# A ninth table looked up in blocks 3 and 5 of a recommendation tower, compares that add the partition's number, and an earlier dense part in the last block

## The chip, the cores and the metric

The kernel runs on one core of one Trainium2 chip. The metric is its device time in microseconds: the median over several executions, lower is better.

## The reference

For each of 2048 examples, 26 rows of 128 numbers are looked up, one in each of 26 tables, and stacked with the example's dense vector of 128 to 27 features. The products of every pair of features (351) and the dense vector are the input of three layers: 479 to 512 and 512 to 256, each with bias and relu, and 256 to 1.

```python
e = jnp.stack([tbl_0[ids[:, 0]], ..., tbl_25[ids[:, 25]]], axis=1)
combined = jnp.concatenate([e, r_dense_x[:, None, :]], axis=1)
interact = jnp.einsum('bfd,bgd->bfg', combined, combined)
z = interact[:, TRIU_I, TRIU_J]                     # 351 pairs
h = jnp.concatenate([z, r_dense_x], axis=1)
h = jnp.maximum(h @ W_top1 + b_top1, 0.0)
h = jnp.maximum(h @ W_top2 + b_top2, 0.0)
y = h @ W_top3
```

Nine tables have 1000 rows (features 1, 2, 5, 7, 8, 10, 11, 16, 20), nine 1250, seven 12500, one 125000.

## The kernel before

The examples are cut into 16 tiles of 128, and two tiles make a block, s = 0 to 7 (tile 15 is the second tile of block 7). The unrolled program gives each engine its own list, and semaphores tie them together; each engine works strictly in the order of its list.

**Rows by gather.** Features in GROUPS (18 of them, feature 20 in the second group) come by an indirect DMA that GpSimd (POOL) issues, 128 rows each, one per feature and tile (`gather`, line 417). The rows of a tile lie in one of two buffers, and the gathers for tile t of block s wait until ScalarE has drained that buffer's rows of block s - 1. Feature 9 of the second tile of blocks 2 to 7 comes instead row by row, by DMAs that SyncE (SP) issues, in 24 batches of 32 rows (line 382). TensorE (PE) transposes landed rows into PSUM, four features to a fill (`rows_fill`, line 509; fills 0 to 2, then 3, 4 and 5, each with a landing of its own to wait for), and ScalarE (ACT) copies them into `features`.

**Rows by lookup.** The eight tables in LOOKUPS stay in SBUF, eight chunks of 125 rows, split into a high and a low part. VectorE (DVE) makes one-hot columns: it compares the row numbers of a block, spread over 125 partitions, with each chunk's number (`build`, line 975; short compares over 128 examples, long ones over 256 in block 0). PE multiplies chunk by one-hot (`lookup_part`, line 464): one table of a block takes 16 matmuls of 256 columns, in four parts, and 16 short compares on DVE, eight for each half of its chunks. Three buffers hold halves of one-hots (HOTS). Row numbers are kept in DRAM, and a DMA spreads them for the next block, the first four tables and the last four apart. After each spread DVE adds minus eight times the partition's number, in place (line 966, the shift: two per block from block 1 on).

**A block on PE.** First come the six fills of the first tile, with the layers of the previous block between them, then the first tile's products (gram, eight groups of eight matmuls, line 538), with the lookups of the next block's first four tables between the groups (`gram_beside_lookups`, two parts to a group). The six fills of the second tile follow, and its gram with the other four tables. ACT drains each gram group (line 766). DVE turns and packs the drained products into z (`pack`, lines 982 and 990), which PE transposes for layer 1.

**The startup.** SP loads the eight tables in order, the seventh (k = 6) into `scratch`. ACT copies each to `table_hi`; PE copies that to PSUM; DVE subtracts (`split`, line 1149) and builds block 0's one-hots. Ahead of all that PE runs 28 matmuls on zeros (WARM, line 733). SP then waits for DVE's compares, spreads block 1's row numbers, loads the first layer's weights and begins the batches by row; ahead of batch 2 it loads the second layer's weights, which ACT and DVE split in block 1 (line 1055).

**The last block.** Its first tile (14) and second (15) go through the layers one after the other. After tile 14's gram PE fills groups 0 to 3 of tile 15, then multiplies the dense part of tile 14 (`tile_dense`, line 582), and then that of tile 15, for which it waits for ACT (the drained dense feature) and for DVE (the third layer of block 6, behind `pack` of tile 14).

Of the kernel before, what the change touches and what calls it, by code (L numbers as in the profile page):

```python
# [22 lines left out]
def dlrm_tower(nc, dense, ids, tables, w1, b1, w2, b2, w3, out):  # L23
    fp32, f32r = mybir.dt.float32, mybir.dt.float32r
    fp16, i32, u8 = mybir.dt.float16, mybir.dt.int32, mybir.dt.uint8
    ALU = mybir.AluOpType
    ACT = mybir.ActivationFunctionType

    P = 128
# [34 lines left out]
    SECOND_WEIGHTS = 2  # L64
# [17 lines left out]
    NT = NO + 1  # L82
# [6 lines left out]
    AT = [sum(len(x) for x in LOOKUPS[:g]) for g in range(NL)]  # L89
    WARM = 28  # L90
# [34 lines left out]
    assert sorted(ONEHOT + SLOTS) == list(range(F)) and all(tables[f].shape[0] == ROWS for f in ONEHOT)  # L125
# [13 lines left out]
    with ctx:  # L139
# [10 lines left out]
        ids_rows = sb("ids_rows", [P, SB], fp16)  # L150
        row_ids = sb("row_ids", [SUPER * NT, 2, P], i32)
        rows_by_row = sb("rows_by_row", [P, 2, D], fp32)
        minus_row = sb("minus_row", [P, 1], fp32)
# [3 lines left out]
        zeros = sb("zeros", [P, P], fp16)  # L157
        ident_r = sb("ident_r", [P, P], f32r)
        table_hi = sb("table_hi", [RP, NO, CH, D], f32r)
        table_lo = sb("table_lo", [RP, NO, CH, D], f32r)  # L160
        ids_all = sb("ids_all", [P, NL, 2, SB], fp16)
# [6 lines left out]
        ids_half = slots_flat[0][:, 0:SB // 2].bitcast(fp16).rearrange("p (t k) -> p t k", t=2)[:, :, 0:SUPER * NT]  # L168
        scratch = sb("scratch", [P, RING * SB + 2 * ZC * ZK], fp32)
# [4 lines left out]
        zT_hi = sb("zT_hi", [ZK + 1, ZC, SB], f32r)  # L174
        zT_lo = sb("zT_lo", [ZK + 1, ZC, SB], f32r)
        h1 = sb("h1", [P, N1 // P, SB], f32r)
        h1_lo = sb("h1_lo", [P, N1 // P, SB], f32r)
# [10 lines left out]
        def place(flat, n):  # L188
# [6 lines left out]
                     + [place(scratch[:, RING * SB + 2 * ZC * ZK - CH * D:], 0),  # L195
# [96 lines left out]
        def ids_half_of(half):  # L292
            return ids_all[0:RP, half * NL // 2:(half + 1) * NL // 2].rearrange("p g j c -> p (g j) c")
# [896 lines left out]
```

## Time and profile before

| | |
|---|---|
| time, median of 3 runs | 383.22 us (382.44 to 383.53) |
| the profiled execution | 382.98 us, its span 381.1 us |
| PE matmul busy | 362.8 us (95%), 3020 instructions |
| PE weight loads busy | 350.8 us (92%) |
| VectorE (DVE) | 254.2 us (67%), 1262 instructions |
| ScalarE (ACT) | 237.3 us (62%), 697 instructions |
| GpSimd (POOL) | 270.9 us (71%), 289 instructions |
| TensorE's granted clock | 1.000 throughout |
| DMA | 30.31 MB, mean 80 GB/s |

Busy times count an instruction from start to end; matmuls overlap, so a sum of their durations is more than the time they fill, and the distance from start to start tells what one costs. POOL's gathers show as busy only while their descriptors are made; the short gap before the next one is listed as "issue".

### The profile page before, as it was taken

The page shows a single profiled execution, that of the slowest core. Times are in us where ns is not written, and L with a number is a line of the kernel's source. Part 1 is how long each engine was busy: PE and PEld are TensorE (multiplying, and loading weights), DVE is VectorE, ACT ScalarE, POOL GpSimd, SP SyncE. Part 2 cuts the span into 40 slices and gives each one's busy share as a digit, 9 for nine tenths or more (in the row PEclk, how much of TensorE's full clock was granted, in tenths as well). Part 3 has the DMA queues.
Part 4 walks back from the last instruction along what each step waited for, and adds up shares of the span by engine and source line. Part 5 has one row for each costly group of instructions (what it writes and reads, how often), then busy time and mean ns, then how long its engine had stood idle before and what let it go on. Part 6 is the DMA issues. An engine that isn't in the chain of part 4 may idle for free. (4 is left out here: it accounts for less than half of the span.)

```text
span 381.1 us, 10329 instructions
## 1 busy us (share of the span) xinstructions
PE 362.8 (95%) x3020; PEld 350.8 (92%) x3020; DVE 254.2 (67%) x1262; ACT 237.3 (62%) x697; POOL 270.9 (71%) x289
## 2 busy tenths in 40 slices
PE   6899989999997999989998999999999999989897
PEld 4778979999997999989998999989999899989896
DVE  6799868668767567547685567666674577851345
ACT  5455587766765576655767467656767558656652
POOL 5777777777777777777777777777777777777500
PEclk9999999999999999999999999999999999999999
DMA  8974413422231322314131222313132231212100
GB/s 225 244 160 120 118 51 91 135 65 77 67 85 50 78 64 70 76 56 93 51 91 53 64 82 63 85 51 91 52 77 67 62 87 52 65 51 58 50 2 1
DMA packets 23139, 30.31 MB, mean 80 GB/s; under 512 B 12307, under 2 KB 16091, under 8 KB 23083
## 3 DMA queue, kind: packets, MB, share of 16 engines
q0 software_dynamic: 9024, 18.50, 18.8%
q1 hardware_dynamic: 6963, 7.17, 7.3%
q10 hardware_dynamic: 7096, 3.99, 3.5%
q8 instruction: 24, 0.39, 0.4%
q14 instruction: 32, 0.26, 0.2%
HBM read 29.59 MB, written 0.05 MB: 78 GB/s over the span
## 5 line engine op out<-in xcount | busy, mean ns | idle before, releaser
L417 POOL DMA_INDIRECT rows<-in_tbl,gather_ids x282 | 270.1, 958 | 88.2 <-issue 85.7
L975 DVE TENSOR_SCALAR onehot<-ids_all 125x128 fp32r<-125x128 f16 (+1 forms) x960 | 161.6, 256 | 42.4 <-PE lookp L464 38.5
L766 ACT ACTIVATE gram_sb<-gramp 27x104 f32<-27x104 f32 x490 | 121.8, 249 | 68.1 <-PE gramp L538 61.6
L538 PE MATMUL gramp<-features 128*123 128x104 f32 x992 | 122.3, 268 | 2.0 <-ACT features L766 1.8
L538 PEld LDWEIGHTS gramp<-features 128*123 128x123 f32 x992 | 116.1, 187 | 2.5 <-issue 2.5
L464 PE MATMUL lookp<-onehot,table_hi 125*128 125x256 f32 x512 | 91.6, 301 | 0.3
L464 PE MATMUL lookp<-onehot,table_lo 125*128 125x256 f32 x512 | 82.5, 284 | 0.0
L464 PEld LDWEIGHTS lookp<-onehot,table_hi 125*128 125x128 f32 x512 | 70.3, 192 | 2.3 <-DVE onehot L975 1.8
L464 PEld LDWEIGHTS lookp<-onehot,table_lo 125*128 125x128 f32 x512 | 71.0, 191 | 0.2
L982 DVE STREAM_TRANSPOSE gram_sb<-gram_sb 128x832 f32<-128x832 f32 (+2 forms) x18 | 17.1, 948 | 41.5 <-issue 29.5
L766 ACT ACTIVATE features<-lookp 128x512 f32<-128x512 f32 x32 | 26.2, 865 | 19.1 <-PE lookp L464 18.8
L766 ACT ACTIVATE features<-fillp 128x512 f32<-128x512 f32 (+1 forms) x64 | 33.7, 546 | 6.0 <-PE fillp L509 6.0
L766 ACT ACTIVATE features<-gramp 128x512 f32<-128x512 f32 (+2 forms) x36 | 30.8, 854 | 9.0 <-PE gramp L509 5.0
L509 PE MATMUL fillp<-ident,rows 128*128 128x128 f32 x176 | 28.9, 275 | 4.0 <-DMA rows<-in_tbl,gather_ids 3.9
L509 PEld LDWEIGHTS fillp<-ident,rows 128*128 128x128 f32 x176 | 21.0, 140 | 6.7 <-issue 5.3
L830 ACT ACTIVATE h<-mlpp 128x512 fp32r<-128x512 f32 x14 | 8.4, 597 | 27.2 <-PE mlpp L561 27.2
L561 PE MATMUL mlpp<-zT_hi,w1z_hi 126*128 126x256 f32 (+1 forms) x84 | 24.9, 297 | 0.0
L561 PE MATMUL mlpp<-zT_lo,w1z_hi 126*128 126x256 f32 (+1 forms) x84 | 23.6, 281 | 0.0
L561 PE MATMUL mlpp<-zT_hi,w1z_lo 126*128 126x256 f32 (+1 forms) x84 | 23.5, 280 | 0.0
L509 PE MATMUL gramp<-ident,rows 128*128 128x128 f32 x122 | 18.8, 274 | 4.1 <-DMA rows<-in_tbl,gather_ids 3.9
L509 PEld LDWEIGHTS gramp<-ident,rows 128*128 128x128 f32 x122 | 14.0, 140 | 5.6 <-issue 5.2
L575 PE MATMUL mlpp<-w_hi,h 128*128 128x256 f32 x56 | 18.1, 323 | 0.0
(116 smaller groups left out, 321.2 us busy)
## 6 DMA issues: line engine op xcount, KB each, us to landing
rows_by_row<-in_tbl SPq DMA_DIRECT2D x768, 0.5 KB
rows<-in_tbl,gather_ids POOLq DMA_INDIRECT x282, 2.5
ids_all<-ids_dram ACTq DMA_DIRECT2D x8, 250.0 KB
features<-in_tbl SPq DMA_DIRECT2D x4, 448.0 KB
ids_all<-ids_dram ACTq DMA_DIRECT2D x8, 125.0 KB
rows<-in_tbl SPq DMA_DIRECT2D x2, 448.0 KB
rows<-in_r_dense_x ACTq DMA_DIRECT2D x14, 64.0 KB
stage<-in_W_top SPq DMA_DIRECT2D x1, 512.0 KB, 4.0
```

The costliest lines, as they stand in the source:

```text
L417: pool.indirect_dma_start(rows[:, t, SLOTS.index(f), :], None, tables[f], bass.IndirectOffsetOnAxis(ap=gather_ids[:, s * 2 + t, f:f + 1], ...
L464: last = pe.matmul(lookp[g % 2][:, j * SB:(j + 1) * SB], table[:, k, half * CH // 2 + c, :], onehot[:, m % HOTS, c, :], start=(n == 0 and ...
L509: last = pe.transpose(fillp[bank][:, j * D:(j + 1) * D], src, ident[:, :])
L538: last = pe.matmul(bank[0:GW, q * 4 * GC:(q + 1) * 4 * GC], quad.rearrange("d j f -> d (j f)")[:, 0:GW], quad[:, :, 0:GC], start=True, sto ...
L561: last = pe.matmul(units(n), w[z_rows(c), c, n * P:(n + 1) * P], zT[z_rows(c), c, :], start=False, stop=(c == ZC - 1 and w is w1z_lo), ski ...
L575: last = pe.matmul(mlpp[:, 0, t * N2:(t + 1) * N2], h[:, c, t * P:(t + 1) * P], w[:, c, :], start=(c == 0 and w is w2_hi and h is h1), sto ...
L766: return act.activation(o, i, ACT.Copy)
L830: act.activation(h1[:, 2 * half:2 * half + 2, :], mlpp[:, half, :].rearrange("p (n k) -> p n k", n=2), ACT.Relu).then_inc(h1_ready, 1)
L975: last = dve.tensor_scalar(onehot[:, m % HOTS, c, at], ids_all[0:RP, g, j, at], float(half * CH // 2 + c), None, ALU.is_equal)
L982: return dve.transpose(gramsT[:, :, :].rearrange("p g f -> p (g f)")[:, flat], grams[:, :, :].rearrange("p g q -> p (g q)")[:, flat])
```

## The change

Feature 20 becomes a ninth table in SBUF. In blocks 3 and 5 it is looked up by one-hots and neither gathered nor transposed; in all other blocks it is gathered as before. Its row numbers are spread for every block (ten rows of numbers per block instead of nine, with feature 9's). The lookup is done in the block before, behind the other tables of the second tile, three parts to a gram group there instead of two, and drained as a group of its own, so that the two PSUM banks of lookups alternate across blocks.

Room is found for it: z has one buffer instead of two and lies in `grams`; the second half of h1 lies in `zT_hi` and `zT_lo`; the numbers' rows share `rows_by_row`; `zeros`, and with it the 28 matmuls on zeros, is gone. The seventh table is loaded where the third was, so SP waits for the third's split, and it comes last of the eight. Table 20 is loaded into `stage` ahead of batch 4 of the loads by row, after a wait for the low part of the second weights. ACT makes its high part in block 2 during the second tile's gram drains, and DVE its low part ahead of its first compares.

The row numbers are no longer shifted. Every compare adds the partition's number itself, as an operand per partition, and then compares. In the last block tile 14's dense part stands ahead of fills 0 to 3 of tile 15.

```diff
+    NINTH, NINTH_BLOCKS = 20, [3, 5]
+    def filled_of(g, s):
+        return [f for f in GROUPS[g] if not (f == NINTH and s in NINTH_BLOCKS)]
-        return [f for g in PARTS[part] for f in GROUPS[g] if f != NF and not by_row(s, t, f)]
+        return [f for g in PARTS[part] for f in filled_of(g, s) if f != NF and not by_row(s, t, f)]
-    WARM = 28
+    def hots_of(s):
+        return NO + (s in NINTH_BLOCKS)
+    def groups_of(s):
+        return NL + (s in NINTH_BLOCKS)
...
-        z = scratch[:, RING * SB:].rearrange("p (t n) -> p t n", t=2)
+        z = grams.rearrange("p f q -> p (f q)")[:, 0:ZC * ZK]
+        h1 = [h1_first[:, :, :], zT_hi[:, 1:ZC, :]]
+        h1_lo = [h1_lo_first[:, :, :], zT_lo[:, 1:ZC, :]]
...
@@ SyncE
-            for k, f in enumerate(ONEHOT):
+            for k in [*range(NO - 2), NO - 1]:
...
             sp.wait_ge(ids_ready, 1)
             sp.dma_start(ids_dram, ids_rows[0:SUPER * NI, :]).then_inc(ids_stored, 16)
+            sp.wait_ge(lo_ready, ROWS_PLACES + 1)
+            load_table(NO - 2)
...
+                if batch == LAST_TABLE:
+                    sp.wait_ge(w2_lo_ready, 1)
+                    load_table(NO)
                 load_rows(batch)
@@ TensorE
+                if (first or k == NO) and half == 0:
                     pe.wait_ge((hi_ready, lo_ready)[n % 2], k + 1)
...
-                parts = [(k, n) for k in range(t * NO // 2, (t + 1) * NO // 2) for n in range(4)]
+                parts = [(k, n) for k in range(t * HALF, HALF if t == 0 else hots_of(s + 1)) for n in range(4)]
+                each = (len(parts) + GP - 2) // GP
...
-                    for g in range(3):
-                        rows_fill(s, 1, g)
-                    rows_fill(s, 1, 3)
                     tile_dense(phase, 0, 0)
                     tile_dense(phase, 0, 1)
+                    for g in range(4):
+                        rows_fill(s, 1, g)
                     wait_drained(pe, s, ROWT[1][DENSE_GROUP])
...
-            pe.wait_ge(zeros_made, 1)
-            for _ in range(WARM):
-                pe.matmul(gramp[1][:, 0:P], zeros[:, :], zeros[:, :], start=True, stop=True)
@@ ScalarE
-               act.activation(ids_all[:, g]..., fillp[bank][:, 0:n], ACT.Identity, bias=minus_row[:, :])
+               copy(ids_all[:, AT[g]:AT[g] + len(LOOKUPS[g])]..., fillp[bank][:, 0:n])
...
                     next_dense(s, 1)
+                    if s + 1 == NINTH_BLOCKS[0]:
+                        act.wait_ge(table_loaded[NO], 32)
+                        copy(table_hi[:, NO], table_raw[NO]).then_inc(hi_ready, 1)
...
                     drain_lookup(s + 1, after, 3)
+                    if s + 1 in NINTH_BLOCKS:
+                        drain_lookup(s + 1, after, 4)
@@ VectorE
-                elif k % HALF == 0:
+                elif k in (0, HALF):
                     dve.wait_ge(ids_spread[k // HALF], spreads_until(s) * 16)
-                    numbers = ids_half_of(k // HALF).rearrange("p k c -> p (k c)")
-                    dve.tensor_scalar(numbers, numbers, minus_row[0:RP, :], None, ALU.add).then_inc(ids_shifted, 1)
-                    dve.wait_ge(ids_shifted, (s - 1) * 2 + k // HALF + 1)
...
-                            last = dve.tensor_scalar(onehot[:, m % HOTS, c, at], ids_all[0:RP, g, j, at],
-                                                     float(half * CH // 2 + c), None, ALU.is_equal)
+                            last = dve.tensor_scalar(onehot[:, m % HOTS, c, at], ids_all[0:RP, k, at],
+                                                     minus_row[0:RP, :], float(half * CH // 2 + c),
+                                                     ALU.add, ALU.is_equal)
...
-                if s > 0:
-                    dve.wait_ge(z_filled, s * 2 + t - 1)
+                if s + t > 0:
+                    dve.wait_ge(z_filled, s * 2 + t)
...
                 build(s + 1, 7)
+                if s + 1 in NINTH_BLOCKS:
+                    if s + 1 == NINTH_BLOCKS[0]:
+                        dve.wait_ge(hi_ready, NO + 1)
+                        dve.tensor_tensor(table_lo[:, NO], table_raw[NO], table_hi[:, NO], ALU.subtract).then_inc(lo_ready, 1)
+                    build(s + 1, 8)
                 pack(s, 1)
```

`hot` and `pair` count one-hot tables and lookup groups over blocks of unlike size; `load_table(k)` is the two DMAs of table k that stood in the loop.

## Rows read from the trace of the kernel before

**Rows 1.** Waits, whole run: tile and line <- releaser: us, times, longest

```profile
POOL rows L417 <- issue: 85.7, 281, 0.3
PE gramp L509 <- DMA rows<-in_tbl,gather_ids: 3.9, 6, 1.3
PE fillp L509 <- DMA rows<-in_tbl,gather_ids: 3.9, 6, 0.8
```

**Rows 2.** Timeline, POOL: start us, us, engine, line, operation [idle before <-releaser]

```profile
4.18 1.10 POOL L417 DMA_INDIRECT rows<-in_tbl,gather_ids  x1 [2.55 <-DMA gather_ids<-in_ids]
...
117.48 0.94 POOL L417 DMA_INDIRECT rows<-in_tbl,gather_ids  x1 [0.30 <-issue]
...
359.07 0.95 POOL L417 DMA_INDIRECT rows<-in_tbl,gather_ids  x1 [0.30 <-issue]
```

**Rows 3.** Page, part 6: DMA issues: count, KB each, us to landing

```profile
rows<-in_tbl,gather_ids POOLq DMA_INDIRECT x282, 2.5
```

**Rows 4.** Timeline, PE, row fills of block 2 and of tile 15

```profile
118.85 0.63 PE L509 MATMUL gramp<-ident,rows 128*128 128x128 f32 x4 [1.34 <-DMA rows<-in_tbl,gather_ids]
120.07 0.30 PE L509 MATMUL fillp<-ident,rows 128*128 128x128 f32 x1 [0.59 <-DMA rows<-in_tbl,gather_ids]
...
356.32 0.63 PE L509 MATMUL fillp<-ident,rows 128*128 128x128 f32 x4 [0.79 <-DMA rows<-in_tbl,gather_ids]
```

**Rows 5.** Timeline, PE, startup: lookups, then row transposes, back to back

```profile
17.24 0.64 PE L464 MATMUL lookp<-onehot,table_lo 125*128 125x256 f32 x4
17.72 0.64 PE L464 MATMUL lookp<-onehot,table_hi 125*128 125x256 f32 x4
...
31.17 0.60 PE L509 MATMUL gramp<-ident,rows 128*128 128x128 f32 x4
31.61 0.60 PE L509 MATMUL fillp<-ident,rows 128*128 128x128 f32 x4
```

**Rows 6.** Timeline, POOL and DVE, where a shift meets a gather

```profile
36.22 1.70 POOL L417 DMA_INDIRECT rows<-in_tbl,gather_ids  x1 [0.30 <-issue]
36.74 0.36 DVE L966 TENSOR_SCALAR ids_all<-ids_all,minus_row 125x1024 f16<-125x1024 f16 x1
...
141.20 0.48 DVE L966 TENSOR_SCALAR ids_all<-ids_all,minus_row 125x1024 f16<-125x1024 f16 x1
141.41 1.09 POOL L417 DMA_INDIRECT rows<-in_tbl,gather_ids  x1 [0.30 <-issue]
```

**Rows 7.** Timeline, DVE, second tile of block 2

```profile
150.83 3.90 DVE L975 TENSOR_SCALAR onehot<-ids_all 125x128 fp32r<-125x128 f16 x24
155.27 1.37 DVE L975 TENSOR_SCALAR onehot<-ids_all 125x128 fp32r<-125x128 f16 x8 [0.54 <-PE lookp L464]
```

**Rows 8.** Groups by line and shape: count | busy us, mean ns | idle

```profile
L975 DVE TENSOR_SCALAR onehot<-ids_all 125x128 fp32r<-125x128 f16 x896 | 145.5, 252 | 41.1 <-PE lookp L464 38.5 <-DVE onehot L975 0.4
L1031 DVE SCALAR_TENSOR_TENSOR h_lo<-lookp,h 128x256 fp32r<-128x256 f32 x2 | 0.8, 425 | 4.3 <-ACT h L825 4.3
```

**Rows 9.** Timeline, startup: PE before it speeds up, DVE period, table 6

```profile
14.99 1.05 PE L464 MATMUL lookp<-onehot,table_lo 125*128 125x256 f32 x4
...
23.23 1.22 DVE L1149 TENSOR_TENSOR table_lo<-features,mlpp 125x1024 fp32r<-125x1024 f32 x1
24.36 2.02 DVE L975 TENSOR_SCALAR onehot<-ids_all 125x256 fp32r<-125x256 f16 x8
...
25.04 1.04 ACT L766 ACTIVATE table_hi<-scratch 125x1024 fp32r<-125x1024 f32 x1
```

**Rows 10.** Line 382, SyncE: duration ns min/median/max, first and last start us

```profile
L382 SPq DMA_DIRECT2D rows_by_row<-in_tbl x768: 227/228/392, 44.8 to 351.2; - x192
```

**Rows 11.** Timeline, DVE, block 1: low part of the second weights

```profile
88.63 1.28 DVE L1055 TENSOR_TENSOR w_lo<-stage,w_hi 128x1024 fp32r<-128x1024 f32 x1
```

**Rows 12.** Timeline, PE, last block: dense part of tile 15

```profile
359.28 0.71 PE L582 MATMUL mlpp<-scratch,w1d 128*128 128x128 f32 x4 [0.31 <-ACT scratch L766]
360.30 0.71 PE L582 MATMUL mlpp<-scratch,w1d 128*128 128x128 f32 x4
```

More of the change, by code:

```diff
@@ L88, in dlrm_tower, with hot, pair @@
     NL = len(LOOKUPS)
-    AT = [sum(len(x) for x in LOOKUPS[:g]) for g in range(NL)]
-    WARM = 28
+    LOOKUPS = LOOKUPS + [[NINTH]]
+    AT = [sum(len(x) for x in LOOKUPS[:g]) for g in range(NL + 1)]
+    def hots_of(s):
+        return NO + (s in NINTH_BLOCKS)
+    def hot(s, k):
+        return sum(hots_of(u) for u in range(s)) + k
+    def groups_of(s):
+        return NL + (s in NINTH_BLOCKS)
+    def pair(s, g):
+        return sum(groups_of(u) for u in range(s)) + g
     HOTS = 3
@@ L124, in dlrm_tower @@
     assert QG * 4 * GC <= 512
-    assert sorted(ONEHOT + SLOTS) == list(range(F)) and all(tables[f].shape[0] == ROWS for f in ONEHOT)
+    assert sorted(ONEHOT + SLOTS) == list(range(F)) and all(tables[f].shape[0] == ROWS for f in TABLES)
     ROWT = [[("rows", t, g) for g in range(len(GROUPS))] for t in range(2)]
@@ L223, in dlrm_tower @@
         gather_ids_loaded = sem("gather_ids_loaded")
-        table_loaded = [sem(f"table_loaded{k}") for k in range(NO)]
+        table_loaded = [sem(f"table_loaded{k}") for k in range(NT)]
         w1z_loaded = sem("w1z_loaded")
@@ L450, in lookup_part @@
             def lookup_part(s, k, n):
-                g = max(x for x in range(NL) if AT[x] <= k)
+                g = max(x for x in range(NL + 1) if AT[x] <= k)
                 j, half = k - AT[g], n // 2
-                m = (s * NO + k) * 2 + half
+                m = hot(s, k) * 2 + half
                 first = s == 0
@@ L458, in lookup_part @@
                 if n == 0 and j == 0 and not (first and g < 2):
-                    pe.wait_ge(lookup_drained, s * NL + g - 1)
-                if first and half == 0:
+                    pe.wait_ge(lookup_drained, pair(s, g) - 1)
+                if (first or k == NO) and half == 0:
                     pe.wait_ge((hi_ready, lo_ready)[n % 2], k + 1)
@@ L463, in lookup_part @@
                 for c in range(CH // 2):
-                    last = pe.matmul(lookp[g % 2][:, j * SB:(j + 1) * SB], table[:, k, half * CH // 2 + c, :],
+                    last = pe.matmul(lookp[pair(s, g) % 2][:, j * SB:(j + 1) * SB], table[:, k, half * CH // 2 + c, :],
                                      onehot[:, m % HOTS, c, :], start=(n == 0 and c == 0),
@@ L520, in features_ready @@
                     wait_drained(pe, s, name)
-                pe.wait_ge(lookup_drained, s * NL + NL)
+                pe.wait_ge(lookup_drained, pair(s, groups_of(s)))
             def gram(s, phase, t, groups):
@@ L642, in gram_beside_lookups @@
                     gram(s, phase, t, (g,))
-                    for k, n in parts[2 * (g - 1):2 * g if g < GP - 1 else len(parts)]:
+                    for k, n in parts[each * (g - 1):each * g if g < GP - 1 else len(parts)]:
                         lookup_part(s + 1, k, n)
@@ L810, in drain_lookup @@
                 n = len(LOOKUPS[g])
-                copy(dst, lookp[g % 2][:, 0:n * SB].rearrange("d (f t c) -> d t c f", f=n, t=2)).then_inc(lookup_drained, 1)
+                copy(dst, lookp[pair(s, g) % 2][:, 0:n * SB].rearrange("d (f t c) -> d t c f", f=n, t=2)).then_inc(lookup_drained, 1)
             def high_z(s, t):
@@ L953, in build @@
             def build(s, k, parts=(0, 1)):
[L958 to L959 removed]
                 if s == 0:
[L961 to L963 removed]
+                    if k in AT and parts[0] == 0:
+                        wait_drained(dve, 0, ("ids", AT.index(k)))
+                elif k in (0, HALF):
                     dve.wait_ge(ids_spread[k // HALF], spreads_until(s) * 16)
[L965 to L967 removed]
                 for half in parts:
[L970 removed]
+                    m = hot(s, k) * 2 + half
                     if m >= HOTS:
```

119 lines of the change are left out of this document (57 added, 62 removed).

## The prediction

> **What bounds the kernel now.** I read the waits of the whole run first, then the timeline of POOL, then PE at the places where the two meet. POOL (GpSimd) issues 282 row gathers, and in front of 281 of them it waited for nothing but its own issue [rows 1]: no buffer ever held it up. The first starts at 4.18 and the last at 359.07 [rows 2], so one gather costs (359.07 - 4.18) / 281 = 1.263 us, and the 35 of a block (two tiles of 18, less the one loaded by row) 44.2 us. PE (TensorE) is filled with work too, but it does wait for landed rows, 3.9 + 3.9 = 7.8 us over the run in 12 places [rows 1]. So the two run side by side, and in blocks 2 to 7 POOL is the slower by a little. In block 2 PE stands 1.34 + 0.59 = 1.93 us ahead of fills 4 and 5 [rows 4]. This is the last gather of the tile: it starts at 117.48 [rows 2] and lands 2.5 us later [rows 3], at 120.0, when PE goes on. In tile 15 it waits 0.79 us more [rows 4]. That leaves 7.8 - 1.93 - 0.79 = 5.08 us for the fills of blocks 3 to 7, about 1.0 each. Hence PE's own work in a block is about 44.2 - 1.0 = 43.2 us. Two things follow: work taken from POOL is worth at most what PE waits, and work added to PE in blocks 2 to 7 costs nothing until those waits are used up.
>
> **The ninth table.** In blocks 3 and 5 feature 20 is no longer gathered: 2 gathers fewer in each, 4 x 1.263 = 5.05 us off POOL, 1.26 after the first tile of block 3, 3.8 after the first of block 5, 5.05 from its second tile on. PE gains a lookup in block 2 (for 3) and one in block 4 (for 5). One is 16 matmuls; four take 17.72 - 17.24 = 0.48 us start to start [rows 5], so 1.92 us each, 3.84 together. It loses 4 row transposes; four take 31.61 - 31.17 = 0.44 [rows 5]. PE's net is +3.40 us.
>
> **The shift of the row numbers.** Two DVE instructions per block over 1024 numbers are dropped (14 in all). DVE is not waited for in the blocks, so their own time is worth nothing. But they touch POOL: the gather at 141.41 starts under a shift that began at 141.20 and takes 1.09 us, and the one at 36.22, met by the shift at 36.74, takes 1.70 [rows 6], against 0.94 for its neighbours [rows 2]. Only the second lies before the place where POOL sets PE's time and where PE has no other delay: 1.70 - 0.94 = 0.76 us, by which POOL is ahead at the fills of block 2. A zeroing of padding stands beside that gather too; if that was the cause, the 0.76 stays, so the term lies between 0 and 0.76, and I take 0.76, as the shift is what both long gathers share. The Trainium skill (SBUF — State Buffer, Who interferes with whom) says that a VectorE instruction in a two-port mode holds a port pair shared with GpSimd for its whole length, and lists copy, cast and tensor_scalar as able to enter one; a zeroing is not on that list. By that rule the long gather is the shift's doing and the sum is -2.44; were it the zeroing's, it would be -1.68. The trace alone doesn't part the two, though the gather at 141.41 had no zeroing beside it.
>
> **The compares.** All now add a number per partition and then compare. The old form's 24 short ones take 3.90 us, 0.163 each [rows 7], and 8 long ones of the startup 2.02, 0.253 each [rows 9]. No row shows the new form. The nearest with an operand per partition is the shift, 1024 numbers in 0.36 to 0.48 us [rows 6], faster per element than the compares themselves. I take 0 more. From above: if it fell to one element in 1.04 ns, as between the 256 of line 1031 (425 ns, [rows 8]) and the 1024 of line 1149 (1.22 us, [rows 9]), a short one would grow by 128 x (1.04 - 0.70) = 0.04 us (0.70 ns is (0.253 - 0.163) / 128), and a fixed 0.05 may come on top, the order of the spread among the shifts. Below nothing it can't go by much: the old form already has the smaller number of operations.
>
> **The startup.** DVE sets its pace: a split of a table 1.22 and eight compares 2.02 [rows 9], 3.24 us per table. One more cast of row numbers adds about 0.1 us. Removing 28 filler matmuls removes no useful work; PE is still slow long after them, with four lookups in 1.05 us at 14.99 against 0.64 at 17.24 [rows 5, 9]. I take 0; the upper bound is a speed-up that comes two tables later, in Rivals. Table 6 is now loaded after the split of table 2, about two periods before 23.23, at 17 to 18 us. ACT wants it at 25.04 [rows 9]: 7 us of cover. It is queued on SP ahead of the first spread of row numbers, which waits for DVE until about 24 anyway, and of the first-layer weights. Up to 1.93 - 0.76 = 1.17 us of startup delay on PE is swallowed by its wait in block 2.
>
> **Other waits and moves.** SP now waits for the low part of the second weights before batch 4 of the loads by row, and loads table 20 there. Queued behind it are the remaining 20 batches. The batches run from 44.8 to 351.2 [rows 10], 12.8 us each, so batch 4 comes at about 96, after that subtraction at 88.63 [rows 11]: no stall, cost 0. The table is wanted only in block 2's second tile, from about 147, before the compares of [rows 7]. ACT copies it (1.04 us as in [rows 9]) between gram drains, before most of which it waits for PE; DVE subtracts (1.22) before the ninth compares. With the lookups three parts to a gram group, I count DVE ready some 0.4 us ahead of PE for the ninth table in block 2 and 1.6 in block 4, since it had 0.54 us to wait on PE before its last compares [rows 7]. Cost 0, bounded by 2 us over both. The larger spread DMA and the single z buffer (pack now waits for a fill that PE has long done, ACT's drains already stand behind it in its own order) cost 0.
>
> **Dense part first.** In the last block 8 matmuls of tile 14 (at most 8 x 0.12 = 1.0 us) move ahead of four row fills. Before, they stood behind and covered ACT's drains; PE then waited at 359.28 for ACT. If rows are early, the old order would reach that point sooner, the new one spends the wait of 0.79 us [rows 4] on the dense part instead. Either way PE stops again at 360.30 [rows 12] for DVE, which is packing tile 14 and finishing the third layer of block 6. That chain starts at the last gram and none of the fills is in it. So this move is worth 0, and so is the wait of 0.79.
>
> **The sum.** PE passes the fills of block 2 earlier by 0.76. From there on, POOL is ahead: in block 3 the rows are 1.26 + 0.76 = 2.0 us early while PE is about level with before, and the lead only grows. So the 5.08 us of waits vanish and PE's 3.40 us of net work come on: -0.76 - 5.08 + 3.40 = -2.44 us. From the profiled execution, 382.98 us (span 381.1), this gives 380.5. The median shown is 383.22, 0.24 more, so I forecast 380.6, own range 379.8 to 381.6.
>
> **Rivals.**
> 1. The startup grows past its 1.17 us of cover. With PE slow for two more tables, each would need 16 x 0.24 + 0.86 = 4.7 us instead of 3.24, 2.9 in all: +1.8, 382.4. For it: fillers gone, table 6 late. Against: PE was slow after the fillers as well.
> 2. New waits take the place of the old: DVE or ACT late for the ninth table, or ACT's drains at the fills now that rows no longer hide them. About 1 us in each of two blocks: 382.5. Against: block 1 has no wait for rows and no other long one there.
> 3. Slower than before: the new compare costs more. Its place is the startup (64 in a row on the setting engine) and the second tile of each block. At 0.05 us more each the startup grows by 64 x 0.05 - 1.17 = 2.0, the second tiles by 8 x 0.4 = 3.2 against some 2.8 us of lead (the 0.54 it waited, and of three buffers nearly two filled ahead), 0.4 in 7 blocks, and the ninth tables by about 1: -2.4 + 2.0 + 2.8 + 1 = +3.4, 386. At 0.09, the bound, it is beyond 400. It decides from about 0.05 us.
> 4. Also slower: the new compare delays gathers as the shift does. At 1.09 - 0.94 = 0.15 us on each of 278 gathers POOL grows by 42 us less the 5.8 saved: 419. It decides from 0.02 us a gather. Against: gathers beside today's compares take 0.94. By the page named above every tensor_scalar with both ends in SBUF could hold the pair, the old compares as well as the new.
> 5. The ninth table brings more: POOL further ahead, all 1.93 us of block 2 gone: 379.4.
> 6. The change does less than it says: PE's waits for rows return at once, POOL's gathers being slower elsewhere. Then it is the same 383; I count it with 2.
>
> **How the numbers follow.** The forecast has 0.55, rival 1 0.12, rival 2 with 6 0.13, rival 3 0.12, rival 4 0.03, rival 5 0.05. The range of 8 in 10 goes from 379.2 to 384.0: it takes in the forecast, rivals 1, 2 and 5 and leaves out the slower ones. A difference of 0.3%, 1.15 us, is about what a measurement of this kernel can tell from no change. Faster: forecast and rival 5, with a part of 1 and 2, 0.65. Within: the rest of 1 and 2, 0.20. Slower: 3 and 4, 0.15.
>
> **What would show it.** 278 gathers, none at 1.7 us near 36, the last starting near 353. No wait of PE for rows from block 3 on; fills of block 2 near 119.3. Compares at 0.16 us start to start. DVE's period in the startup still 3.2 us. PE's stop for DVE in the last block still there, some 2.4 us earlier. A compare above 0.2 us, gathers above 1.0 beside them, or waits of PE for one-hots in block 2 would make the prediction wrong.

## The result and the profile after

The changed kernel takes 386.73 us (385.90 to 387.35), the kernel before in the same runs 383.38: a ratio of 1.0087, interval 1.0069 to 1.0104. It is slower, by 0.9%, where 0.7% faster was forecast. The profiled execution took 387.35 us, its span is 385.5 against 381.1.

The first fence is from the page (busy time; then the two costliest lines with busy us, mean ns and idle before).

```profile
span 385.5 us, 10357 instructions
## 1 busy us (share of the span) xinstructions
PE 364.4 (95%) x3020; PEld 351.7 (91%) x3020; DVE 305.1 (79%) x1281; ACT 238.5 (62%) x700; POOL 271.6 (70%) x285
...
L447 POOL DMA_INDIRECT rows<-in_tbl,gather_ids x278 | 270.8, 974 | 87.0 <-issue 83.3
L1001 DVE TENSOR_SCALAR onehot<-ids_all,minus_row 125x128 fp32r<-125x128 f16 (+1 forms) x992 | 218.1, 307 | 18.1 <-PE lookp L494 14.1
```

POOL issues 278 gathers, as meant, but their busy time is no less than that of 282 before, and line 1001, the new compare, has a mean of 302 ns for the short form alone, against 252 [rows 8]; its groups by shape:

```profile
L1001 DVE TENSOR_SCALAR onehot<-ids_all,minus_row 125x128 fp32r<-125x128 f16 x928 | 197.9, 302 | 16.8 <-PE lookp L494 14.1
L1001 DVE TENSOR_SCALAR onehot<-ids_all,minus_row 125x256 fp32r<-125x256 f16 x64 | 20.2, 376 | 1.3 <-ACT ids_all L793 1.0
```

The waits of the whole run:

```profile
POOL rows L447 <- issue: 83.3, 273, 0.3
DVE onehot L1001 <- PE lookp L494: 14.1, 7, 2.5
...
PEld lookp L494 <- DVE onehot L1001: 9.7, 17, 1.0
...
PE lookp L494 <- DVE onehot L1001: 5.2, 10, 0.7
```

The two rows of PE waiting for landed rows [rows 1] are gone altogether. In their place stands a wait of PE for one-hots, and DVE, which used to wait 38.5 us for PE before its compares [rows 8], waits 14.1. The timeline of DVE, in the startup and in the second tile of block 2:

```profile
25.20 1.22 DVE L1179 TENSOR_TENSOR table_lo<-features,mlpp 125x1024 fp32r<-125x1024 f32 x1
26.33 2.59 DVE L1001 TENSOR_SCALAR onehot<-ids_all,minus_row 125x256 fp32r<-125x256 f16 x8
...
40.88 13.65 DVE L1001 TENSOR_SCALAR onehot<-ids_all,minus_row 125x128 fp32r<-125x128 f16 x64
...
153.77 7.17 DVE L1001 TENSOR_SCALAR onehot<-ids_all,minus_row 125x128 fp32r<-125x128 f16 x32
160.98 1.23 DVE L1151 TENSOR_TENSOR table_lo<-stage,table_hi 125x1024 fp32r<-125x1024 f32 x1
162.12 3.56 DVE L1001 TENSOR_SCALAR onehot<-ids_all,minus_row 125x128 fp32r<-125x128 f16 x16
```

Eight long compares take 2.59 us instead of 2.02 [rows 9] and the period is 3.75 instead of 3.24; 32 short ones take 7.17, where 24 took 3.90 before [rows 7] (part of the 7.17 is waiting between them; the 64 in a row at 40.88 take 13.65 / 64 = 0.213 us each). PE, at its first gram, in block 2, and in the last block:

```profile
42.23 1.94 PE L568 MATMUL gramp<-features 128*123 128x104 f32 x16 [0.79 <-ACT features L793]
...
155.62 0.74 PE L494 MATMUL lookp<-onehot,table_hi 125*128 125x256 f32 x4 [0.56 <-DVE onehot L1001]
161.00 0.74 PE L494 MATMUL lookp<-onehot,table_hi 125*128 125x256 f32 x4 [0.53 <-DVE onehot L1001]
163.82 0.74 PE L494 MATMUL lookp<-onehot,table_hi 125*128 125x256 f32 x4 [0.75 <-DVE onehot L1001]
...
363.65 0.71 PE L612 MATMUL mlpp<-scratch,w1d 128*128 128x128 f32 x4 [1.19 <-ACT scratch L793]
```

The first gram comes at 42.23; the three waits in block 2 lie in its second tile, where the ninth table's one-hots are due. And POOL:

```profile
159.95 0.94 POOL L447 DMA_INDIRECT rows<-in_tbl,gather_ids  x1 [0.30 <-issue]
161.20 1.82 POOL L447 DMA_INDIRECT rows<-in_tbl,gather_ids  x1 [0.30 <-issue]
163.33 1.06 POOL L447 DMA_INDIRECT rows<-in_tbl,gather_ids  x1 [0.31 <-issue]
...
358.47 0.95 POOL L447 DMA_INDIRECT rows<-in_tbl,gather_ids  x1 [0.30 <-issue]
```

The gather at 161.20 meets DVE's subtraction for the ninth table, the next one the compares. The last starts at 358.47, only 0.6 us earlier than before [rows 2], though four are gone.

As one mark per block I take the start of layer 1's second dense part on PE, which stands right behind fill 5 of the first tile. The table gives it for blocks 2 and 7 and the distances between, in us, from each profiled execution, for all kernels of this study:

| kernel | block 2 | 2 to 3 | 3 to 4 | 4 to 5 | 5 to 6 | 6 to 7 | block 7 |
|---|---|---|---|---|---|---|---|
| before | 120.20 | 44.06 | 44.20 | 43.86 | 44.18 | 44.01 | 340.51 |
| after | 122.78 | 47.57 | 42.64 | 46.59 | 42.64 | 42.71 | 344.93 |
| e1, old compares | 120.49 | 44.95 | 42.63 | 44.94 | 42.64 | 42.72 | 338.37 |
| e2, new compares alone | 122.03 | 42.72 | 44.47 | 44.37 | 44.55 | 44.85 | 342.99 |
| e3, one operation, operand per partition | 122.85 | 47.32 | 42.65 | 46.19 | 42.65 | 42.72 | 344.38 |
| e4, two operations, constants | 121.47 | 45.07 | 42.64 | 44.95 | 42.64 | 42.71 | 339.48 |
| e5, new compares from block 1 on | 121.74 | 47.34 | 42.64 | 46.30 | 42.64 | 42.71 | 343.37 |
| e6, new compares in block 0 only | 121.73 | 44.95 | 42.61 | 44.94 | 42.64 | 42.71 | 339.58 |
| e7, no ninth table | 120.62 | 43.90 | 44.31 | 44.15 | 44.11 | 43.86 | 340.95 |
| e8, dense part behind the fills | 121.50 | 44.95 | 42.64 | 44.95 | 42.64 | 42.72 | 339.40 |
| e9, ninth table in block 3 only | 120.56 | 44.94 | 42.64 | 42.73 | 44.16 | 44.24 | 339.27 |
| e10, shift on ACT | 122.56 | 45.62 | 42.77 | 45.64 | 42.77 | 42.82 | 342.18 |
| e11, e9 and e10 | 122.27 | 45.61 | 42.76 | 42.99 | 44.79 | 44.72 | 343.14 |
| e12, e10 with a gap behind the packing | 119.94 | 45.71 | 42.89 | 45.71 | 42.85 | 43.24 | 340.34 |

After is 2.6 us late at block 2, loses 3.5 and 2.7 more in the stretches that hold the added lookups, and gains 1.3 to 1.6 in each of the other three: 4.4 us late at block 7 and at the end.

### The profile page after: what moved, and what is told of

It reads as the page before. It is cut to its first block and busy times, and to the rows that moved or that the text cites. A ratio compares the mean times of both kernels' runs of the same rounds, so it can differ in the third digit from the quotient of the medians.

```text
span 385.5 us, 10357 instructions
## 1 busy us (share of the span) xinstructions
PE 364.4 (95%) x3020; PEld 351.7 (91%) x3020; DVE 305.1 (79%) x1281; ACT 238.5 (62%) x700; POOL 271.6 (70%) x285
## 5 line engine op out<-in xcount | busy, mean ns | idle before, releaser
L1001 DVE TENSOR_SCALAR onehot<-ids_all,minus_row 125x128 fp32r<-125x128 f16 (+1 forms) x992 | 218.1, 307 | 18.1 <-PE lookp L494 14.1
L494 PE MATMUL lookp<-onehot,table_hi 125*128 125x256 f32 x528 | 94.9, 302 | 5.4 <-DVE onehot L1001 5.2
L494 PE MATMUL lookp<-onehot,table_lo 125*128 125x256 f32 x528 | 85.4, 285 | 0.0
L494 PEld LDWEIGHTS lookp<-onehot,table_hi 125*128 125x128 f32 x528 | 72.6, 193 | 10.0 <-DVE onehot L1001 9.7
L494 PEld LDWEIGHTS lookp<-onehot,table_lo 125*128 125x128 f32 x528 | 73.2, 191 | 0.2
L793 ACT ACTIVATE features<-lookp 128x512 f32<-128x512 f32 (+1 forms) x34 | 27.3, 847 | 20.8 <-PE lookp L494 20.4
L793 ACT ACTIVATE features<-gramp 128x512 f32<-128x512 f32 (+3 forms) x36 | 30.0, 834 | 7.1 <-PE gramp L539 3.3
L1017 DVE COPY gram_sb<-gram_sb 128x78 f32<-128x78 f32 (+2 forms) x144 | 16.6, 188 | 0.6
L591 PEld LDWEIGHTS mlpp<-zT_hi,w1z_hi 126*128 126x128 f32 (+1 forms) x84 | 15.8, 188 | 0.8
L591 PEld LDWEIGHTS mlpp<-zT_lo,w1z_hi 126*128 126x128 f32 (+1 forms) x84 | 16.0, 190 | 0.1
```

The costliest lines, as they stand in the source:

```text
L494: last = pe.matmul(lookp[pair(s, g) % 2][:, j * SB:(j + 1) * SB], table[:, k, half * CH // 2 + c, :], onehot[:, m % HOTS, c, :], start=(n ...
L591: last = pe.matmul(units(n), w[z_rows(c), c, n * P:(n + 1) * P], zT[z_rows(c), c, :], start=False, stop=(c == ZC - 1 and w is w1z_lo), ski ...
L793: return act.activation(o, i, ACT.Copy)
L1001: last = dve.tensor_scalar(onehot[:, m % HOTS, c, at], ids_all[0:RP, k, at], minus_row[0:RP, :], float(half * CH // 2 + c), ALU.add, ALU.i ...
L1017: last = dve.tensor_copy(z[:, ZAT[b]:ZAT[b] + ZB * n].rearrange("p (r n) -> p r n", r=ZB), rows_b)
```

## The experiments

**e1: the old compares and the shift back.** All else of the change stays.

```diff
+                    dve.tensor_scalar(numbers, numbers, minus_row[0:RP, :], None, ALU.add).then_inc(ids_shifted, 1)
...
-                            last = dve.tensor_scalar(onehot[...], ids_all[0:RP, k, at],
-                                                     minus_row[0:RP, :], float(half * CH // 2 + c), ALU.add, ALU.is_equal)
+                            last = dve.tensor_scalar(onehot[...], ids_all[0:RP, k, at],
+                                                     float(half * CH // 2 + c), None, ALU.is_equal)
```

> The changed kernel with the compares of before: the shift of the row numbers is back (in ACT's copy in block 0, two in-place DVE instructions per later block) and each compare has its one constant again; ninth table, dense part first and the rest stay. Theory A, the dearer compare (0.213 against 0.163 us start to start for a short one, 0.323 against 0.253 for a long one) is the whole of the loss: the ninth table then brings what the prediction gave without the 0.76 us of the shift, -5.08 + 3.40 = -1.7 us, about 381.6 us; DVE's period per table in the startup 3.24 us, no wait of PE for one-hots in blocks 2 and 4. Theory B, the ninth table or the removed filler matmuls cost time of their own: 384 us or more with the old compares too, with PE waiting in block 2 or 4 or the first fills late.

Measured: 381.04 us against 383.04, ratio 0.9953 (0.9936 to 0.9970). This is theory A. One group by shape, and PE's waits up to block 2:

```profile
L1006 DVE TENSOR_SCALAR onehot<-ids_all 125x128 fp32r<-125x128 f16 x928 | 150.1, 250 | 34.8 <-PE lookp L495 32.5
```

```profile
38.13 1.94 PE L569 MATMUL gramp<-features 128*123 128x104 f32 x16 [0.78 <-ACT features L794]
...
75.90 0.63 PE L540 MATMUL gramp<-ident,rows 128*128 128x128 f32 x4 [1.38 <-DMA rows<-in_tbl,gather_ids]
...
118.90 0.63 PE L540 MATMUL gramp<-ident,rows 128*128 128x128 f32 x4 [0.16 <-DMA rows<-in_tbl,gather_ids]
120.36 0.30 PE L540 MATMUL fillp<-ident,rows 128*128 128x128 f32 x1 [0.83 <-DMA rows<-in_tbl,gather_ids]
```

The compare is back at a mean of 250 ns. PE starts its first gram at 38.13, as before (38.09 in the kernel before), so neither the missing fillers nor the late table 6 delay the end of the startup. DVE in block 2's second tile:

```profile
151.09 5.24 DVE L1006 TENSOR_SCALAR onehot<-ids_all 125x128 fp32r<-125x128 f16 x32
156.37 1.23 DVE L1155 TENSOR_TENSOR table_lo<-stage,table_hi 125x1024 fp32r<-125x1024 f32 x1
157.51 2.53 DVE L1006 TENSOR_SCALAR onehot<-ids_all 125x128 fp32r<-125x128 f16 x16
```

32 compares, the subtraction and 16 more, and PE does not wait for them; it does wait 0.28 us at 164.29 for the packing of z that DVE does behind them. The stretch takes 44.95 us, where the prediction's terms give 43.04 + 1.92 - 0.11 = 44.85 (43.04 is the 44.06 of before less a fifth of the 5.08 us of waits).

**e2: the new compares alone, in the kernel before.**

```diff
-                    dve.tensor_scalar(numbers, numbers, minus_row[0:RP, :], None, ALU.add)
...
-                                                     float(half * CH // 2 + c), None, ALU.is_equal)
+                                                     minus_row[0:RP, :], float(half * CH // 2 + c), ALU.add, ALU.is_equal)
```

> The kernel before with the new compares alone (add the partition's number, then compare; no shift). The startup grows by 64 dearer compares, some 4.2 us, of which the 1.93 us that PE waits in block 2 cover a part. Theory A1, PE's late start is all: +2.3 us, about 385.7, and PE has no waits for rows after block 2. Theory A2, the new compares also lengthen the gathers beside them (1.01 against 0.94 us; 1.279 us a gather over the run against 1.263) and POOL, with all its 282 gathers, sets the pace again: last gather at 4.1 + 281 x 1.279 = 363.5 instead of 359.1, +4.4 us, about 387.8. Rival: the compare costs nothing by itself, 383.

Measured: 385.87, ratio 1.0078 (1.0063 to 1.0094); between the two, and nearer to A1. One group, and PE in block 7:

```profile
L971 DVE TENSOR_SCALAR onehot<-ids_all,minus_row 125x128 fp32r<-125x128 f16 x896 | 191.1, 303 | 20.7 <-PE lookp L464 17.8 <-DVE onehot L971 0.3
```

```profile
341.51 0.63 PE L509 MATMUL gramp<-ident,rows 128*128 128x128 f32 x4 [1.10 <-DMA rows<-in_tbl,gather_ids]
342.85 0.30 PE L509 MATMUL fillp<-ident,rows 128*128 128x128 f32 x1 [0.71 <-DMA rows<-in_tbl,gather_ids]
```

PE comes 1.8 us late to block 2 and has no wait for rows there or in block 3 (42.72 us), which is A1. From block 4 on it waits for rows again and each block takes 44.4 to 44.85 us instead of 44.1: POOL itself has become slower (last gather at 361.87), which is A2, but by 2.8 us and not by 4.4.

**e3 and e4: which half of the new compare costs.** e3 compares in one operation with a number per partition; e4 is e1 with two operations and two constants.

```diff
 e3
-                                                     minus_row[0:RP, :], float(half * CH // 2 + c), ALU.add, ALU.is_equal)
+                                                     chunk_row[0:RP, half * CH // 2 + c:half * CH // 2 + c + 1], None,
+                                                     ALU.is_equal)
 e4
-                                                     float(half * CH // 2 + c), None, ALU.is_equal)
+                                                     0.0, float(half * CH // 2 + c), ALU.add, ALU.is_equal)
```

> The changed kernel with one-operation compares against a number per partition (eight times the partition plus the chunk, an operand of 125 x 1), no shift. It parts the two halves of the new compare. If the operand per partition is what costs, the short compares stay at 0.21 us start to start and the time near 386.7 us. If the second operation costs, they return to 0.163, the long ones to 0.253, and the time is the forecast's 380.6 us. Gathers beside them 1.01 us in the first case, 0.94 in the second.

> The changed kernel with the shift back and compares of two operations with two constants (add 0, then compare). If the second operation costs, short compares 0.21 us start to start and about 387 us, a little above the changed kernel as the shifts come on top. If the operand per partition costs, short compares 0.163 and the time of the run with the old compares, about 381.6 us.

Measured: e3 386.54, ratio 1.0088 (1.0072 to 1.0104), as the changed kernel; e4 381.94, ratio 0.9977 (0.9951 to 1.0004), near e1. The group of e3, then eight long compares on DVE in each:

```profile
L1004 DVE TENSOR_SCALAR onehot<-ids_all,chunk_row 125x128 fp32r<-125x128 f16 x928 | 196.8, 300 | 17.0 <-PE lookp L497 14.3
```

```profile
30.08 2.57 DVE L1004 TENSOR_SCALAR onehot<-ids_all,chunk_row 125x256 fp32r<-125x256 f16 x8
```

```profile
30.39 2.06 DVE L1006 TENSOR_SCALAR onehot<-ids_all 125x256 fp32r<-125x256 f16 x8
```

2.57 against 2.06 us: the operand per partition is the whole price of the new compare (2.59), and the second operation adds nothing that shows (2.02 with one, [rows 9]).

**e5 and e6: the new compares from block 1 on only, and in block 0 only.**

```diff
+                            if s == 0:    # e6: if s > 0
+                                last = dve.tensor_scalar(..., float(half * CH // 2 + c), None, ALU.is_equal)
+                            else:
                                 last = dve.tensor_scalar(..., minus_row[0:RP, :], float(...), ALU.add, ALU.is_equal)
```

> The changed kernel with the compares of before in block 0 (the shift in ACT's copy there) and the new ones, with their operand per partition, from block 1 on. It prices the compare in the blocks alone. Theory A: the startup is as before, PE passes the fills of block 2 near 120.6 instead of 122.8 us, and the two lookups of the ninth table still cost what they cost in the changed kernel (47.6 and 46.6 us from fills to fills in the blocks with it, against 42.6 in the others), since DVE is late there: 2.2 us below the changed kernel, 384.6. Rival: DVE is late in blocks 2 and 4 only because it starts late; then these blocks take 44.9 us as with the old compares and the time is 381.

> The reverse: the new compares in block 0 alone, the old ones and the shift in later blocks. Theory A: PE comes 4.2 us late out of the startup, 2.3 us of it are left at the fills of block 2 and at the end (122.8 + 217.9 instead of 120.5 + 217.9), blocks 2 and 4 take 44.9 us: 2.3 us above the run with the old compares, 383.3. Rival: POOL's slack swallows all of the late start: 381.

Measured: e5 385.79, ratio 1.0082 (1.0060 to 1.0103); e6 381.88, ratio 0.9977 (0.9968 to 0.9986), with the kernel before at 382.72. e5 in block 2, at its fills and in its second tile, and the first gram of e6:

```profile
120.32 0.63 PE L539 MATMUL gramp<-ident,rows 128*128 128x128 f32 x4 [0.86 <-DMA rows<-in_tbl,gather_ids]
121.60 0.30 PE L539 MATMUL fillp<-ident,rows 128*128 128x128 f32 x1 [0.66 <-DMA rows<-in_tbl,gather_ids]
...
159.72 0.74 PE L494 MATMUL lookp<-onehot,table_hi 125*128 125x256 f32 x4 [0.38 <-DVE onehot L1006]
162.55 0.74 PE L494 MATMUL lookp<-onehot,table_hi 125*128 125x256 f32 x4 [0.76 <-DVE onehot L1006]
```

```profile
42.18 1.94 PE L569 MATMUL gramp<-features 128*123 128x104 f32 x16 [0.79 <-ACT features L794]
```

e6 starts its first gram 4.05 us later than e1, yet is only 1.2 us behind it at block 2 and at block 7: e1 waits for rows on the way, 1.38 us in block 1 and 0.99 in block 2, and e6 in neither, so a late PE uses up what it would have waited. The time of e6 lies between the 383.3 of theory A and the rival's 381. In e5 the startup is in time, but the lengthened gathers let PE pass block 2 at 121.74 all the same, and DVE is late in blocks 2 and 4 though it did not start late (47.34 and 46.30 us); the time is 1.2 us above theory A's 384.6. Against e1's mark in block 7 (338.37) the parts are 1.2 us for block 0 and 5.0 for the rest: 1.25 by block 2, 2.4 in block 2 to 3 and 1.4 in 4 to 5. Together 6.2 of the 6.6 us between e1 and the changed kernel. These parts come from one profile of each kernel; by the ratios they are 0.9 (e6) and 4.9 us (e5), against 5.1 between e1 and the changed kernel, each uncertain by about 1 us.

**e7 and e8: without the ninth table; with the dense part behind the fills.** Both from e1.

```diff
 e7
-    NINTH, NINTH_BLOCKS = 20, [3, 5]
+    NINTH, NINTH_BLOCKS = 20, [99]
...
 e8
-                    tile_dense(phase, 0, 0)
-                    tile_dense(phase, 0, 1)
                     for g in range(4):
                         rows_fill(s, 1, g)
+                    tile_dense(phase, 0, 0)
+                    tile_dense(phase, 0, 1)
```

> The run with the old compares, and without the ninth table: its blocks are moved beyond the last, its load is left out, feature 20 is gathered everywhere. What is left of the change: one z buffer, table 6 late, no filler matmuls, dense part first. Theory A: all of the gain of 2.0 us came from the ninth table, POOL sets the pace again and the time is that of the kernel before, 383.0. Rival: the rest gave or cost something, then it is off 383 by that.

> The run with the old compares, with tile 14's dense part behind fills 0 to 3 again. Forecast: worth nothing, as PE stops for DVE anyway before the dense part of tile 15: 381.1, and the same distance from tile 14's last gram to that stop. Rival: the earlier dense part gives 0.4 to 1 us, then this run is at 381.5 to 382.

Measured: e7 383.30, ratio 1.0017 (1.0008 to 1.0026): the gain is the ninth table's, and the rest of the change costs 0.2%. POOL's last gather starts 0.5 us later than before (359.55 against 359.07); what delays it I did not find. e8 381.22, ratio 0.9956 (0.9940 to 0.9971), the same as e1. PE in e8's last block:

```profile
357.77 0.71 PE L613 MATMUL mlpp<-scratch,w1d 128*128 128x128 f32 x4 [0.29 <-ACT scratch L794]
359.18 0.71 PE L613 MATMUL mlpp<-scratch,w1d 128*128 128x128 f32 x4 [0.37 <-DVE mlpp L1074]
```

In the old order PE reaches tile 15's dense part after a wait of 0.29 us for ACT, where e1 waits 1.19, as the changed kernel does. But in both orders the half behind z waits for DVE (in e1 0.07 us, its weight load 0.30), and it starts 5.77 us after tile 14's last gram in both (353.41 to 359.18, in e1 352.37 to 358.14), as in the kernel before (354.53 to 360.30). Nothing is won.

**e9, e10, e11: one lookup instead of two; the shift on ACT; both.** All from e1. e10 moves the shift of each half of the numbers into ACT's list, ahead of where DVE needs it.

```diff
 e9
-    NINTH, NINTH_BLOCKS = 20, [3, 5]
+    NINTH, NINTH_BLOCKS = 20, [3]
 e10
-                    dve.tensor_scalar(numbers, numbers, minus_row[0:RP, :], None, ALU.add).then_inc(ids_shifted, 1)
...
+                act.activation(numbers, numbers, ACT.Identity, bias=minus_row[0:RP, :]).then_inc(ids_shifted, 1)
```

> The run with the old compares, with the ninth table looked up in block 3 alone: two gathers fewer instead of four, one added lookup instead of two. PE passes the fills of block 3 at 165.4 as with two, then gains on POOL, which is 2.5 us ahead of the kernel before: both meet near block 6, and block 7 is set by POOL at 340.5 - 2.5 = 338.0, against 338.4 with two. Theory, the gain is the smaller of what POOL is relieved of and what PE waits less its added work: 380.7 to 381.0, within 0.4 us of the run with two. Rival, each lookup of the ninth table gives its own half: 382.

> The run with the old compares, with the shift of the row numbers on ACT instead of DVE. It tests the 0.76 us that the prediction gave to the shift's meeting with a gather. If the shift lengthens gathers, those of 1.1 to 1.8 us beside it are gone, the one at 36.2 too, PE passes the fills of block 2 up to 0.8 us earlier, and the time is 380.3 to 380.6. If the zeroing beside it does, the gather at 36.2 stays at 1.7 us and the time at 381.0. ACT's added instructions (two a block, about 1 us each) stand where it waits for PE; if they don't, PE waits for drained banks and the time rises.

> Both together: ninth table in block 3 alone, shift on ACT. Where POOL sets the pace at the end, as expected with one block, the shift's collisions count fully (some 2 us over the run before): 379.8 to 380.4, the fastest of the three. Rival: PE sets the pace throughout and it is as the run with the shift on ACT alone.

Measured: e9 382.34, ratio 0.9972 (0.9957 to 0.9988); e10 384.00, 1.0015 (1.0001 to 1.0029); e11 384.98, 1.0027 (1.0014 to 1.0041). All three are slower than theory had them. In e9 POOL sets the pace again in blocks 6 and 7:

```profile
337.85 0.63 PE L540 MATMUL gramp<-ident,rows 128*128 128x128 f32 x4 [0.57 <-DMA rows<-in_tbl,gather_ids]
339.14 0.30 PE L540 MATMUL fillp<-ident,rows 128*128 128x128 f32 x1 [0.66 <-DMA rows<-in_tbl,gather_ids]
```

That was expected, but POOL is there later than reckoned: the mark of block 7 is 339.3, not 338.0, and 0.9 us behind that of e1. So one lookup seems to give less than two (the intervals of the two ratios overlap), and the time is the rival's 382. e10 and e11 were misses. POOL and DVE in block 2 of e10 show why:

```profile
142.38 0.94 POOL L448 DMA_INDIRECT rows<-in_tbl,gather_ids  x1 [0.30 <-issue]
143.26 1.03 DVE L1028 COPY gram_sb<-gram_sb 128x78 f32<-128x78 f32 x9
143.63 1.85 POOL L448 DMA_INDIRECT rows<-in_tbl,gather_ids  x1 [0.30 <-issue]
144.20 2.58 DVE L1013 TENSOR_SCALAR onehot<-ids_all 125x128 fp32r<-125x128 f16 x16
```

A gather that starts while DVE packs z, with eight compares directly behind, takes 1.85 us and ends at 145.48, about when those eight end (144.20 + 8 x 0.163 = 145.5); its neighbour takes 0.94. Of the gathers in e10 that start under the pack copies ahead of compares, four take 1.44 to 1.85 us, and two that start within 0.21 us of the first copy take 0.95. PE's mark in block 2 comes at 122.56, later than in e1.

The gather near 36 us was the one that the 0.76 us of the prediction came from. It takes 1.16 us in e10, but there it starts 0.3 us after the zeroing (36.32 against 36.00). In e11, also without the shift on DVE, the two start together, as in the kernel before:

```profile
36.31 0.59 DVE L1172 MEMSET features<- 128x640 f32 x1 [0.20 <-DVE onehot L1013]
36.30 1.49 POOL L448 DMA_INDIRECT rows<-in_tbl,gather_ids  x1 [0.31 <-issue]
```

1.49 us against 1.69 in e1, which has the shift: 0.2 us is the shift's.

**e12: e10 with a wait of DVE for its own last pack copy**, and one for its own subtraction of the second weights.

```diff
                 pack_blocks(t, range(len(ZN))).then_inc(z_packed, 1)
+                dve.wait_ge(z_packed, s * 2 + t + 1)
...
+                dve.wait_ge(w2_lo_ready, 1)
```

> The run with the shift on ACT, where DVE goes on from packing z straight into eight compares, and six gathers that started beside the packing took 1.65 to 1.88 us, ending when those eight compares end. Here DVE waits for its own last pack copy before it goes on (and for its own subtraction of the second weights), which costs it a tenth of a microsecond each and leaves a gap. Theory, a gather that meets a run of DVE instructions without a gap is held until the first gap: the long ones fall to 1.0 to 1.4 us, PE passes the fills of block 2 near 121 instead of 122.6, and the time falls from 384.0 to 382 to 383. Rival, the packing itself holds them, or the longer ACT instructions cost the time: gathers and time as before.

Measured: 383.39, ratio 1.0005 (0.9989 to 1.0021); against e10's 1.0015 the time moves in the direction expected, by less than the intervals can tell, and misses the 382 to 383. The same meeting in its block 0, and the subtraction of the second weights with a gather beside it:

```profile
53.53 1.02 DVE L1028 COPY gram_sb<-gram_sb 128x78 f32<-128x78 f32 x9
54.04 0.95 POOL L448 DMA_INDIRECT rows<-in_tbl,gather_ids  x1 [0.30 <-issue]
54.59 2.61 DVE L1013 TENSOR_SCALAR onehot<-ids_all 125x128 fp32r<-125x128 f16 x16
...
89.80 1.23 DVE L1093 TENSOR_TENSOR w_lo<-stage,w_hi 128x1024 fp32r<-128x1024 f32 x1
90.35 1.49 POOL L448 DMA_INDIRECT rows<-in_tbl,gather_ids  x1 [0.30 <-issue]
```

The first gather starts beside the pack copies and takes 0.95 us; none of the eleven that start so is long any more (0.94 to 0.95). The one under the subtraction stays long in spite of the wait behind it: 1.49 us, 1.88 in e10. With that, the last gather starts at 353.34 (358.86 in e10), and the mark in block 2 is at 119.94, the earliest of all. The time does not follow to e1's since the ninth table's stretches take 45.7 us and the others up to 43.2: ACT's added instructions (1.15 and 1.36 us each) reach PE, whose weight loads for the row fills wait 3.7 us for ACT's drains, where in e1 they wait 0.7. The two effects of e10 are so told apart in the profiles, though not in the time.

## Why the prediction was wrong

**The step that failed is the compares, "I take 0 more".** Its nearest row was the shift, which has an operand per partition and is fast over 1024 numbers [rows 6]. The row had no partner without the operand, so it could not show the operand's price. In these short instructions it is 0.05 us (128 numbers) and 0.07 (256): inside the bound of 0.09 that the text gave, but not at the end of it that was taken. e3 and e4 show that it is the operand and not the second operation; e1 shows that without it the change is faster, 381.04 us against 386.73, or 5.1 us by the two ratios.

**The price was spread over the wrong places in rival 3,** which is what happened, with 386 against 386.7 (its +3.4 on 383.2 is 386.6). It gave the startup 2.0 us net, the second tiles of all blocks 2.8, the ninth table about 1. The profiles: block 0 1.2 (e6), the second tiles without a ninth table nothing (42.64 us in after and in e1 alike), the two with it 2.4 and 1.4 (e5), and 1.25 by later rows at block 2.

**Gathers are delayed too.** Rival 4 put them at 1.09 us if so; beside the new compares they take 1.01 to 1.07, and with collisions POOL's last gather comes 2.8 us later in e2. Only some 65 of 282 gathers take 1.0 us or more in e2. Rival 4 therefore is true as a mechanism, at 2.8 us of its 42.

**The ninth table's sum held, partly by luck.** Without the 0.76 us it was -5.08 + 3.40 = -1.68; e1 measured -2.0 us by medians, -1.8 by its ratio. But both terms were too small in size, and the errors partly cancel. The vanished waits were worth 1.3 to 1.5 us a block (44.1 less 42.64 and the dropped transposes), more than the 1.0 that the rows of waits show. And a stretch with a lookup takes 44.95 - 42.64 = 2.3 us more than one without, not 1.92. Of the 0.4 between them 0.28 is the wait for the packing of z: DVE kept up with the one-hots of blocks 2 and 4, as counted, but not with what stands behind them.

**The shift's 0.76 us did not come.** The prediction took the shift as what both long gathers share. In e11, with the shift gone from DVE and the gather near 36 us placed as before, about 0.2 us goes (1.69 to 1.49). Gathers that start under the shift alone take 0.96 us (at 41.05 in e6, at 36.56 in e4). The rest comes with the zeroing or with the compares right behind it, which no run parts: under the zeroing at 13.17 of the changed kernel a gather takes 0.95. That kernel has no gather of 1.7 us near 36, as forecast, but its zeroing comes only at 40.38, and the gather beside it takes 1.02. Moreover, the shift, with its own wait, had also been a gap between packing and compares, and without it other gathers got longer by more.

**Startup, SP's waits, the dense part** were worth 0, as said (e1, e8), although in e1 PE was faster only from about 18.4 us on instead of 17.2 (in e7, also without the fillers, from 16.7, so the fillers are not what decides it). Rival 1 priced a slow matmul at 0.24 us, but the four at 14.99 are over at the next start, 15.84: 0.21 each. PE also waits 1.38 us for rows in block 1 of e1, where it had not before; block 2 swallows this. That new wait was not foreseen. It is not the ninth table's, as e7 has it too (1.88 us), and what delays those rows was not tried.

## What to carry to other kernels

Price an operand per partition at the size of instruction that will carry it: here it is a third of a short one (0.05 us on 0.163), and a row of one long instruction (0.36 to 0.48 us for 1024 numbers) did not show it. It is not a fixed cost alone, as it grows from 0.05 to 0.07 us between 128 and 256 numbers. When an engine with a third of its time idle gets dearer instructions, look for the one stretch in which it is just in time, as the added one-hots of the ninth table were here; the average tells nothing of it. Look at the startup too, and at the other engine's instructions beside it. And where two engines set the pace in turn, work moved from one to the other pays only up to the waits of the second, which the run with two lookups shows (the fastest here, 381.0 us): POOL lost four gathers, 5.05 us, and the time fell by 1.8.

## What was not expected of the hardware

An operand of 125 x 1 adds 0.05 us to a compare of 128 numbers and 0.07 to one of 256, while a second operation with a constant adds nothing measurable (e3, e4).

How long the making of a gather on POOL takes depends on what VectorE does beside it. Beside pack copies that end in a wait it is the usual 0.94 to 0.95 us (e12). Where VectorE goes on from the copies into compares without a gap it is 1.44 to 1.85 us, unless the gather starts at the very beginning of the copies (e10). A gather that starts well inside a subtraction of two tensors in SBUF is long either way: it ends about 0.8 us after the subtraction, with compares right behind it (e1: 156.59 to 158.41, the subtraction to 157.59) or a wait (e12: 90.35 to 91.84, the subtraction to 91.02); in e10 the one at 90.41, with compares right behind, ends 1.2 us after it. Gathers that start within 0.03 us of the subtraction's start take 0.94 to 0.95 (e8 at 157.35, e12 at 156.06). The startup's subtractions, one of whose inputs is in PSUM, leave gathers at 0.94 to 0.95 us (eight in the changed kernel). The Trainium skill (SBUF — State Buffer, Who interferes with whom) states that the loser fully blocks for the instruction that holds the shared ports; the trace agrees that a gather is blocked, and in e10 it stays so about 1.2 us beyond the end of the copies at 144.3, through the compares that follow.
